# An attention and FFN layer on one core: an output block moved, products narrowed, an FFN cast reordered

## The diff under test

The first output block of the last tile of a unit (where the step has no context product, two output blocks and a query quarter) is issued right behind the scores, ahead of the transposes. The minimum of 256 columns for scores is dropped. In the context product the last key tile of a side is multiplied with the right 128 queries alone, and the sides of units in the first query block are one part each. In the FFN the low part of step 13 goes ahead of the cast of the next down weights.

```diff
-                return [(0, max(width, NSMALL))]
-            return [(0, QB), (QB, max(width, QB + NSMALL))]
+                return [(0, width)]
+            return [(0, QB), (QB, width)]
...
+            if half < TPB:
+                left, right = [(0, 0, 2)], [(1, 0, 4)]
...
+                right = slice((2 * side + 1) * P, (side + 1) * 2 * P)
                 tiles = b * TPB + 2 * side + 2
-                for j in range(j0, j1):
+                for j in range(j0, min(j1, tiles - 1)):
                     at = j + TPB * (1 - b)
                     pe.matmul(CTX[:, c], v_hi[:, j, :], pT_hi[:, at, c], start=(j == 0), stop=False)
                     pe.matmul(CTX[:, c], v_hi[:, j, :], pT_lo[:, at, c], start=False, stop=False)
-                    mm = pe.matmul(CTX[:, c], v_lo[:, j, :], pT_hi[:, at, c], start=False, stop=(j == tiles - 1))
+                    if j == tiles - 2:
+                        pe.matmul(CTX[:, right], v_hi[:, j + 1, :], pT_hi[:, at + 1, right], start=False, stop=False)
+                        pe.matmul(CTX[:, right], v_hi[:, j + 1, :], pT_lo[:, at + 1, right], start=False, stop=False)
+                        pe.matmul(CTX[:, right], v_lo[:, j + 1, :], pT_hi[:, at + 1, right], start=False, stop=False)
+                    mm = pe.matmul(CTX[:, c], v_lo[:, j, :], pT_hi[:, at, c], start=False, stop=(j == tiles - 2))
...
+                parts = pv_parts(n)
+                last = query_last(n) and w < NU
+                ahead = last and not parts and len(blocks) > 1
+                if ahead:
+                    out_block_at(n, blocks[0][0], blocks[0][1])
                 if n:
                     turn(n - 1)
-                parts = pv_parts(n)
-                last = query_last(n) and w < NU
...
-                for k, bank, _ in blocks[min(len(parts), len(blocks)) if last else 1 if between else 0:]:
+                for k, bank, _ in blocks[1 if ahead or between else min(len(parts), len(blocks)) if last else 0:]:
                     out_block_at(n, k, bank)
...
+            def low_part(m):
+                s = m % 2
+                dve.wait_ge(hi_done, m + 1)
+                dve.tensor_tensor(mid_lo[s][:, :], mid[:, s, :], f32(mid_hi[s][:, :]), ALU.subtract).then_inc(lo_done, 1)
...
+                if m == MT - 1:
+                    low_part(m)
                 if m < LAST:
                     if m:
                         dve.wait_ge(down, m)
                     cast_down(m + 1)
-                dve.wait_ge(hi_done, m + 1)
-                dve.tensor_tensor(mid_lo[s][:, :], mid[:, s, :], f32(mid_hi[s][:, :]), ALU.subtract).then_inc(lo_done, 1)
+                if m != MT - 1:
+                    low_part(m)
```

More of the change, by code:

```diff
@@ L41 @@
 MT = M // P
-NSMALL = 256
 def f32(ap):
```

## The program it belongs to

```python
x = L0_attn_hidden_states                       # (1, 1024, 512)
h = _layernorm(x) * (1 + ca) + sa               # sa, ca, ga, ... come from silu(c) @ wmod
x = x + ga * attention(h)                       # 32 query heads, 8 key/value heads of 128, causal
h = _layernorm(x) * (1 + cb) + sb
x = x + gb * ffn(h)                             # (silu(h @ Wg.T) * (h @ Wu.T)) @ Wd.T, 1792 wide
...
q = rope(dequant_matmul(h, qw_q, scales_q))     # 4-bit weights, scales per 128 input rows
scores = einsum('bhqd,bhkd->bhqk', q, k) / sqrt(128)
attn = softmax(where(causal, scores, min))
ctx = einsum('bhqk,bhkd->bhqd', attn, v)
return dequant_matmul(ctx, qw_o, scales_o)
```

## The kernel as it stood

| | |
|---|---|
| median of 3 runs | 1232.23 us (1230.2 to 1232.66) |
| profiled execution, its own time | 1229.09 us |
| its span | 1227.2 us |
| PE busy | 1125.2 us (92%), 6624 products |
| PE weight loads busy | 937.0 us (76%) |
| DVE (VectorE) busy | 921.3 us (75%) |
| ACT (ScalarE) busy | 627.9 us (51%) |
| POOL (GpSimd) busy | 731.1 us (60%) |

### Its profile

The page is one execution under the profiler, slowest core; times in us unless marked ns, Lnnn a source line. Parts: engine busy times, 40 slices in busy tenths (PEclk is TensorE's granted clock), DMA queues, the critical chain, the costliest instruction groups (busy, mean ns, idle before and its releaser), DMA issues. The chain is left out here.

```text
span 1227.2 us, 19705 instructions
## 1 busy us (share of the span) xinstructions
PE 1125.2 (92%) x6624; PEld 937.0 (76%) x6624; DVE 921.3 (75%) x1583; ACT 627.9 (51%) x1353; POOL 731.1 (60%) x561
## 2 busy tenths in 40 slices
PE   4679999999999999999999999999996899799997
PEld 3468888788878887888788878887875688588786
DVE  6768787877878787878787888787889687654444
ACT  2356556555655565556555655565554454224121
POOL 3679757866786588658865885688567443201100
PEclk9889999999999999999999999999999999899999
DMA  6213211221131123112221322122143120222222
GB/s 215 69 52 87 79 53 44 84 64 53 51 88 54 52 59 80 54 51 68 73 60 44 78 78 55 33 70 78 53 119 105 26 61 12 97 65 65 76 66 94
DMA packets 46269, 84.80 MB, mean 69 GB/s; under 512 B 7308, under 2 KB 7564, under 8 KB 46172
## 3 DMA queue, kind: packets, MB, share of 16 engines
q1 hardware_dynamic: 46172, 83.55, 24.1%
HBM read 60.33 MB, written 2.23 MB: 51 GB/s over the span
## 5 line engine op out<-in xcount | busy, mean ns | idle before, releaser
L788 ACT CAST pT_hi<-ps 128x512 fp32r<-128x512 f32 (+3 forms) x384 | 172.6, 484 | 234.9 <-PE ps L1301 185.4
L977 DVE TENSOR_TENSOR pT_lo<-ps,pT_hi 128x512 fp32r<-128x512 f32 (+3 forms) x384 | 202.8, 549 | 46.7 <-ACT pT_hi L788 45.0
L982 DVE TENSOR_REDUCE neg_max<-ps 128x1 f32<-128x256 f32 (+7 forms) x256 | 190.6, 744 | 47.6 <-PE ps L1292 47.6
L793 ACT ACTIVATE probs<-ps,neg_max 128x256 f32<-128x256 f32 (+7 forms) x256 | 191.5, 748 | 67.6 <-DVE neg_max L982 67.1
L1340 PE MATMUL ps<-pT_hi,v_hi 128*128 128x256 f32 x640 | 187.8, 293 | 1.1 <-DVE acc L930 0.2
L930 DVE SCALAR_TENSOR_TENSOR acc<-ps,s_cols,acc 128x512 f32<-128x512 f32 x225 | 167.4, 745 | 21.3 <-PE ps L1375 19.0
L1341 PE MATMUL ps<-pT_lo,v_hi 128*128 128x256 f32 x640 | 180.7, 282 | 0.0
L1342 PE MATMUL ps<-pT_hi,v_lo 128*128 128x256 f32 x640 | 180.6, 282 | 0.0
L947 DVE SCALAR_TENSOR_TENSOR q_raw<-ps,s_cols,q_raw 128x512 f32<-128x512 f32 x192 | 143.0, 745 | 45.7 <-PE ps L1265 44.5
L653 POOL TENSOR_TENSOR ctx_lo<-ctx_full,ctx_hi 128x512 fp32r<-128x512 f32 x63 | 81.5, 1293 | 156.6 <-ACT ctx_hi L811 156.4
L1301 PE MATMUL ps<-ident,probs 128*128 128x128 f32 x1152 | 170.5, 275 | 0.9 <-DVE pT_lo L977 0.8
(11 more groups left out here) (196 smaller groups left out, 2482.1 us busy)
## 6 DMA issues: line engine op xcount, KB each, us to landing
w_int<-in_wjobs SPq DMA_DIRECT2D x80, 256.0 KB, 2.7
gates<-q_raw SPq DMA_DIRECT2D x128, 128.0 KB, 2.3
z<-r_scratch SPq DMA_DIRECT2D x63, 256.0 KB, 3.5
raw<-in_ffn SPq DMA_DIRECT2D x28, 384.0 KB, 3.1
k_sined<-k_raw SPq DMA_DIRECT2D x32, 128.0 KB, 2.8
pT_hi_place<-in_x SPq DMA_DIRECT2D x3, 1024.0 KB, 9.7
out<-acc SPq DMA_DIRECT2D x8, 256.0 KB, 3.1
ctx_hi_place<-in_wmod SPq DMA_DIRECT2D x1, 1024.0 KB, 5.2
```

The costliest lines, as they stand in the source:

```text
L788: act.copy(turned_parts(n, j0, nj)[0], chunk_view(n, c, nj)).then_inc(turn_hi, 1)
L793: act.activation(probs_view(n), scores_view(n), ACT.Exp, bias=neg_max[:, n % 2:n % 2 + 1], scale=-1.0, accum_out=row_sum[:, unit % 2, t:t ...
L977: dve.tensor_tensor(lo, chunk_view(n, c, nj), f32(hi), ALU.subtract).then_inc(turn_lo, 1)
L982: dve.tensor_reduce(neg_max[:, n % 2:n % 2 + 1], view, AX.XY if len(view.shape) == 3 else AX.X, ALU.min).then_inc(min_ready, 1)
```

## On the chip

New time over old: 0.997, so close to no change.

| | median | runs | ratio to before (95% interval) |
|---|---|---|---|
| before | 1232.33 us | 20 | |
| changed | 1228.57 us (1226.58 to 1230.71) | 20 | 0.997 (0.9964 to 0.9976) |

A forecast was written before the change was run, and what follows sets the result against it. TensorE was taken as the limit in attention, over 90% busy in nearly every slice. 1232 less 11 (block), 5 (narrow products) and 0.4 (FFN) gave about 1216 us; 1217 was forecast, as VectorE keeps a little, range 1204 to 1231.

The forecast's parts named there:

- The moved block: Attention, last tile of a unit: eviction runs under the transposes, 0.54 us less wait in 20 of 29 tiles, 11 us.
- The wait was foreseen, but as a zero: At a group's end, with short next scores, the block waits for the previous quarter's sum instead; such tiles not counted.
- The tile that gave 0.54 us: Last tile read for the loss: quarter could follow the block product of 415.25 by 0.23 us, but starts at 416.02.
- the waits of the other tiles: TensorE's waits in attention tiles other than a unit's last were to stay as they were.
- The narrow products: Context product (384) and scores (192): 576 products go from 256 to 128 columns, about 5 us gained.
- the even 0.01 us for each: Each product of 128 columns in scores and context product priced at 0.11 us, against 0.12 at 256 columns.
- The fear of the other side: Format loses its pace below 256 columns, 0.23 us a product: 63 us more, near 1284 us; slower in all 0.20.
- the way to much faster: Columns alone set the pace, about 0.06 us a narrow product: up to 30 us go, near 1195 us; no own chance.
- the weight loads as the limit of a narrow product: Seven transposes of 128 columns take 0.69 us, 0.10 each, which looked like the pace of their weight loads.
- The FFN's low part: FFN: low part no longer behind the down cast; 0.4 us gained in one of two places where TensorE waits 2.1 us.

## Looking back

### Why the prediction missed

The direction was right, the size was not: 3.8 us where 15 were forecast. (A step, below, is the time from one tile's mask product, the last of its scores, to the next tile's, as a mean over the six middle groups.) The main cause of the gain is the narrow products, above all those of the scores. With them 256 columns wide again, and all else changed, the kernel took 1232.88 us against 1228.57, so they bring 4.3 us, and without them nothing is left. The rest of the change nearly cancels: the moved output block brings 1.2 us, and joining the two parts of the context product costs 2.9 us (1225.71 us with the two parts back). Taken together 4.3 + 1.2 - 2.9 = 2.6 us, against 3.8 measured; the three were undone one at a time, each in the presence of the others, and the medians of a few runs are uncertain by about a microsecond. In the six middle groups of the traces, at full clock, the same three come to 3.97 + 0.75 - 1.51 = 3.21 us, against 2.89 measured there.

**The moved block, forecast at 11 us, is the step that failed.** The forecast read 0.54 us lost before the query quarter of a unit's last tile and took it that the block's eviction, with the block ahead of the transposes, runs under them; 20 of 29 such tiles were to gain it. With the block back behind the transposes the kernel took 1229.76 us, 1.2 us more. The eviction did not go as early as that needs: it starts when its product is there and VectorE has come to it, and VectorE's program still has the minimum of the next scores ahead of it. What the earlier product could give back was at most the time for which VectorE had stood idle in front of the eviction, and the trace of the kernel before shows that time. The units of a group show three cases:

- Units 4 and 6: the minimum ends 0.5 us after the block is out, then the eviction takes 0.74 us. Before, VectorE had been idle for 0.27 or 0.28 us ahead of it. The step falls by 0.30 us, from 3.93 to 3.63, and not by 0.54.
- Unit 5: a pass over the keys (1.38 us) and the minimum (0.81 us) stand ahead, before as after, with no idle time between them and the eviction, and the quarter waits 0.74 us. With the eviction set ahead of the minimum this step fell from 4.33 to 3.61 us and the next grew from 4.55 to 5.28: VectorE was busy for 6.29 of 6.40 us there. It was the limit of those two steps, and the move gains nothing.
- Unit 7, at a group's end: the next scores are short, and the moved block meets the previous quarter's sum. VectorE had been idle for 0.72 us ahead of this eviction, but the product can't come earlier while that sum is open. The wait was foreseen, but as a zero. It is a loss:

Timeline around the last tile of a group in the changed kernel:

```profile
533.11 0.75 DVE L948 SCALAR_TENSOR_TENSOR q_raw<-ps,s_cols,q_raw 128x512 f32<-128x512 f32 x1 [1.10 <-PE ps L1266]
...
533.92 0.50 PE L1380 MATMUL ps<-ctx_hi,wo 128*128 128x512 f32 x1 [0.49 <-DVE q_raw L948]
...
535.79 1.16 DVE L978 TENSOR_TENSOR pT_lo<-ps,pT_hi 128x512 fp32r<-128x512 f32 x2 [0.36 <-ACT pT_hi L789]
...
536.87 0.74 DVE L931 SCALAR_TENSOR_TENSOR acc<-ps,s_cols,acc 128x512 f32<-128x512 f32 x1
...
537.75 0.36 PE L1342 MATMUL ps<-pT_hi,v_hi 128*128 128x256 f32 x1
```

The block waits 0.49 us, and now the transposes wait behind it. So their low part on VectorE comes later, the eviction of the second block comes behind that at 536.87, and the next unit's context product, which needs that bank, starts at 537.75. The two steps took 7.61 us together, against 7.18 before and 7.18 with the block put back alone. The gain of units 4 and 6, 0.60 us a group, loses 0.44 of it here. Over the kernel that is an estimate of 15 times 0.30 less 7 times 0.44, 1.4 us, beside the 1.2 measured.

Two readings of the forecast were loose, and neither made the miss. The tile that gave 0.54 us lies at a group's end, the kind that was then left out; unit 4's tile had lost the same 0.54. And 22, not 20, of the 29 tiles lie elsewhere.

**A cost that the forecast left out.** The forecast had the waits of the other tiles stay. But the change of the context product made one part out of two in the units of the first query block. Output blocks are placed ahead of the parts, so in unit 4's third tile the second block came to stand right ahead of the query quarter that needs its bank. The quarter waits 0.84 us for the eviction, where it had waited next to nothing, and the step grew from 5.42 to 5.62 us although its products became narrower. With the two parts back alone it took 5.35 us.

**The narrow products, forecast at 5 us, were near in sum, at 4.3; the even 0.01 us for each was not, so the agreement is in part luck.** Three narrow score products took 0.28 us up to the mask product and wide ones 0.36; the four products at the end of a context product took 0.46 narrow and 0.47 wide. A step with both fell by 0.10 us. Some of it is returned: the last steps of units 4 to 7 are 0.06 to 0.07 us longer with narrow products than with wide ones, since TensorE reaches VectorE's evictions earlier and waits for them. The fear of the other side, that this format costs more below 256 columns, did not come true (0.11 us from start to start, where that fear had put 0.23). Nor did the way to much faster, that columns alone set the pace; its sum was wrong besides, as 576 times 0.06 is 35 us and, with 11 for the block, the kernel would have ended near 1186 us and not 1195.

The forecast took the weight loads as the limit of a narrow product. The Trainium skill (TensorE: Matmul & The Clock Gate, "LDWEIGHTS (loading the stationary operand)") puts a load at the number of columns divided by 1.2, in ns, which is 107 ns for 128 columns. An estimate from that page, if each product waits for its own load and the loads follow one another, is that narrow products in a row start no closer than about 0.107 us. The trace agrees for the second and the third of three, with 0.11 us to the next start; it does not for the first, with 0.06 us, and the records of these loads last 0.19 us each, longer than by the rule. That the loads are what sets the pace is not shown by a run of its own.

**The FFN's low part, forecast at 0.4 us.** In the step that was reordered the time from the last projection to the first down product went from 1.51 to 1.34 us (1138.98 to 1140.49 before, 1138.69 to 1140.03 after). The low part can't start before ScalarE has written the high part, so the cast ahead of it had been hiding part of that wait. This was read from the two traces and not run alone.

### What to carry to other kernels

Issuing a product earlier frees its bank earlier only if the engine that empties it gets there earlier: read what stands ahead of the eviction in that engine's program, and how long that engine stood idle just before it, as that idle time was all that the move could give back here. When parts of work are joined, look for what was placed between them; the filler between an output block and the next user of its bank was worth 2 to 3 us. And where a wait is to be removed in many tiles, check each kind of tile, since one with short scores turned the gain into a loss.

### What the runs showed of the hardware

Products of 128 columns in this 32-bit format don't lose their pace. Groups by form of the changed kernel (busy us, mean ns):

```profile
L1289 PE MATMUL ps<-kT_hi,qT_hi 128*128 128x256 f32 x64 | 18.3, 285 | 0.0
...
L1290 PE MATMUL ps<-kT_lo,qT_hi 128*128 128x128 f32 x64 | 17.7, 277 | 0.0
...
L1289 PE MATMUL ps<-kT_hi,qT_hi 128*128 128x128 f32 x64 | 14.9, 233 | 1.6 <-DVE v_raw L954 1.6
```

The first narrow product takes 233 ns and the next one 277, close to the 285 of a wide one: behind the first one, starts stay 0.11 us apart at 128 columns as against 0.12 at 256. The first one is followed after 0.06 us. In the context product that gain is lost again behind the wide product at the end (0.17 us from its start to the next, where 0.12 is usual for its width), so four products saved 0.01 us together. In the scores it is kept, and three products saved 0.08 us. What follows there is the bf16 mask product, whose own weight load shows 0.10 us in the trace where the 32-bit loads show 0.19; that this is the reason is not shown.
